# Two gated cross-attention layers and their feed-forward blocks: where the second layer's keys, values and weights are prepared

## The chip, the cores and the metric

One core of one Trainium2 chip runs the whole program. The metric is device time in microseconds (us) of one execution. The engines are PE (TensorE), DVE (VectorE), ACT (ScalarE), POOL (GpSimd) and SP (SyncE, which here issues nearly all transfers).

## The reference

x is 2 x 2048 x 512, the context is 2 x 154 x 512, and everything is float32. With LN a layer norm without parameters, the program computes

```
x += tanh(g_xattn[0]) * attention0(LN(x), ctx, mask)   # q,k,v,o = 512x512 matrices and biases, 16 heads of 32
x += tanh(g_ffn[0])   * (LN(x) @ W[idx] + b[idx])      # "dense": one of 8 matrices, idx = argmax(log_softmax(logits)+gumbel(u))
x += tanh(g_xattn[1]) * attention1(LN(x), ctx)
x += tanh(g_ffn[1])   * quantised_ffn(LN(x))           # 512 -> 2048 -> 512, 8 bit
```

Keys and values have 154 rows per batch. They do not depend on x, so the keys and values of layer 1 can be computed at any time before its attention starts.

## The kernel before, in words

The 4096 rows of x stay in SBUF as 32 tiles of 128 rows (X). The work goes in 8 steps of 512 rows (STEPS, four tiles each; SUB = 4). Every engine has its own program, written out by hand in order, and the engines meet in semaphores.

Float32 products are made in three passes: each operand is split into an upper part (`_hi`, rounded by ACT to fp32r) and a lower part (`_lo`, the rest, made by DVE), and `three_passes` (L940) runs hi*hi, hi*lo and lo*hi. Keys (L991) and values (L999, L1005) are computed in plain float32.

- **Attention of layer l.** `kv(l)` makes keys and values: for each of four groups g, PE multiplies, ACT scales into `k_tmp` (L599) and makes `k_hi` in four pieces of 32 partitions (L604), and DVE makes `k_lo` in four pieces (L797). PE works in two banks and waits for the bank's `a_free`. `prologue(l)` splits the query weights into `wa` and the output weights into `wo`, turns the first 512 normalised rows (XT, four groups, L949) and makes their queries. `units` then runs 8 steps of 16 units; a unit is one group of four heads for 128 rows. Between the units lie events by the table WINDOWS: queries of the step (Q), output of the values (PV), the output rows of the step before (WO at k = 5 to 8), and turning of the next rows (XT). The first step of a layer leaves out what belongs to the step before it, WO among it.
- **Dense.** Each step has eight events, DENSE = OUT 0, XT 0, XT 1, OUT 1, XT 2, XT 3, OUT 2, OUT 3, in four banks. OUT i is the product of 128 turned rows with the dense matrix in `wa`; DVE then adds it to X (`residual`, L732). XT i turns 128 columns of the next step's normalised rows: ACT makes the upper part (L548), DVE the lower one (L724). After XT 3 DVE takes statistics of the tiles two steps ahead (L700), after OUT 2 it aggregates them, POOL makes 1/sqrt (L436, L438), and after OUT 3 DVE normalises them (L713); POOL then adds the bias row to them (L444). Each step begins with PE waiting until all of the step before is free, since `max(n - 3, 0)` counts within a step.
- **Order around the change.** Dense steps 0 to 5 run in a loop; then `kv(1)`; then dense steps 6 and 7; then `prologue(1)`, whose weights come through `raw_a` and `raw_b` (loads in pT and soft) and can be split only once the last dense rows have read `wa`; then layer 1's units.

Of the kernel before, what the change touches and what calls it, by code (L numbers as in the profile page):

```python
# [15 lines left out]
P = 128  # L16
# [114 lines left out]
for l in range(LAYERS):  # L131
# [3 lines left out]
    assert first_tail == [(n, i, u) for n, i, u, _ in carried_from(l, "full")]  # L135
ENDS = [max(EVENTS[l]["end"][0]) for l in range(LAYERS)]
# [6 lines left out]

DENSE = [("OUT", 0), ("XT", 0), ("XT", 1), ("OUT", 1), ("XT", 2), ("XT", 3), ("OUT", 2), ("OUT", 3)]
DENSE_USES = len(DENSE)

# [5 lines left out]
def attention_layers(nc, x, ctxT, mask, gates, cols, rows, weights, W0, logits, u, X, ident, final):  # L152

    ctx = ExitStack()
    with ctx:
# [7 lines left out]
        wa_hi = sb("wa_hi", [P, CH, D], FP32R)  # L163
        wa_lo = sb("wa_lo", [P, CH, D], FP32R)
        wo_hi = sb("wo_hi", [P, CH, D], FP32R)
        wo_lo = sb("wo_lo", [P, CH, D], FP32R)

        k_hi = sb("k_hi", [P, B, CH, HALF], FP32R)
        k_lo = sb("k_lo", [P, B, CH, HALF], FP32R)
# [16 lines left out]
        bk_scaled = sb("bk_scaled", [P, LAYERS, CH], FP32)  # L186
# [22 lines left out]
        zeroed = sem("zeroed")  # L209
        k_lo_zero = sem("k_lo_zero")  # L210
# [12 lines left out]
        pick = sem("pick")  # L223
        split_hi = sem("split_hi")
# [13 lines left out]
        k_tmp_done = sem("k_tmp_done")  # L238
# [20 lines left out]
        k_tmp = kv_spare[:, CH * HALF:(CH + 2) * HALF].rearrange("p (j k) -> p j k", j=2)  # L259
        mask_i = xn[:, 0, 0:HALF].bitcast(I32)  # L260
        mask_f = xn[:, 1, 0:HALF].rearrange("p (b k) -> p b k", b=B)

# [23 lines left out]
        for l in range(LAYERS):  # L286
            part(("kv", l), KV_USES, KV_HIS)
            if l:

                part("dense end", 2 * DENSE_USES - CH, CH)  # L290
# [5 lines left out]
            if l == 0:  # L296
                part("dense", (STEPS - 2) * DENSE_USES, (STEPS - 2) * CH)
# [72 lines left out]
        def _(sp):  # L370
# [8 lines left out]
            def load_qo(l):  # L379

                sp.wait_ge(a_free, at["kv", l][0] + KV_USES)
                load_raw(raw_a, weights[l][0])
                load_raw(raw_b, weights[l][3])

# [30 lines left out]
            load_qo(1)  # L415
            sp.wait_ge(pre_added, 2 * STEPS * SUB)
            sp.dma_start(bo_row[:, :], rows[1].partition_broadcast(P)).then_inc(brow_in, 16)

        @block.gpsimd
        def _(pool):  # L420
            pool.sem_inc(pn_done, CREDIT)
            pool.memset(k_lo[:, :, :, :].bitcast(FP32), 0.0).then_inc(k_lo_zero, 1)
# [51 lines left out]
            def units(l, step, a, h, kind, a_static, b):  # L474
# [9 lines left out]
                for k in ks:  # L484
# [22 lines left out]
            with pool.Fori(0, STEPS - 2) as it:  # L507
                rstd_of(it + (LN_DENSE + 2))
                for s in range(SUB):
                    pre_add(it + (LN_DENSE + 2), (it + 2) * SUB, s)  # L510
# [3 lines left out]
        def _(act):  # L514
# [8 lines left out]
            for l in range(LAYERS):  # L523
                act.activation(bk_scaled[:, l, :], bias_cols[:, 3 * l + 1, :], ACT.Copy, scale=SCALE).then_inc(act_prep, 1)
            act.activation(gate[:, :], gate_raw[:, :], ACT.Tanh).then_inc(act_prep, 1)
            act.wait_ge(zeroed, 1)
            act.wait_ge(act_prep, 3)
# [63 lines left out]
            def kv(l):  # L591
# [3 lines left out]
                for g in range(CH):  # L595
                    act.wait_ge(a_full, a0 + g + 1)
                    if g >= 2:
                        act.wait_ge(a_free, a0 + g - 1)
                    act.activation(k_tmp[:, g % 2, :], work(a0 + g)[:, 0:HALF], ACT.Identity, scale=SCALE,  # L599
                                   bias=bk_scaled[:, l, g:g + 1]).then_inc(k_tmp_done, 1)  # L600
                    act.wait_ge(k_tmp_done, l * CH + g + 1)
                    for h in range(HPG):
                        q = slice(h * HD, (h + 1) * HD)
# [53 lines left out]
        def _(dve):  # L657
# [130 lines left out]
            def kv(l):  # L788
                if l == 0:
                    choice()  # L790
# [988 lines left out]
```

## Time and profile before

| | |
|---|---|
| runs | 1599.12, 1589.15 and 1599.0 us (median 1599.0) |
| the profiled execution | 1588.97 us, span 1587.2 us |
| PE busy | 1339.5 us (84%) |
| DVE busy | 1062.8 us (67%) |
| ACT busy | 896.6 us (56%) |
| POOL busy | 711.3 us (45%) |
| mean granted clock of PE | 0.94 of 2.4 GHz |

Stages of the span: first loads, `kv(0)` and `prologue(0)` until 66.5 us; attention 0 until about 581; dense steps 0 to 5 until 669; `kv(1)` until 701; dense steps 6 and 7 until 726; `prologue(1)` until 748; attention 1 until about 1240; the quantised block until the end. A row of the trace in time order gives the start, the length, engine, line, operation, output and inputs, and in brackets the idle time before it and what ended it; neighbours of one kind are merged (x4 is four instructions).

### The profile page before, as it was taken

The page shows a single profiled execution, that of the slowest core. Times are in us where ns is not written, and L with a number is a line of the kernel's source. Part 1 is how long each engine was busy: PE and PEld are TensorE (multiplying, and loading weights), DVE is VectorE, ACT ScalarE, POOL GpSimd, SP SyncE. Part 2 cuts the span into 40 slices and gives each one's busy share as a digit, 9 for nine tenths or more (in the row PEclk, how much of TensorE's full clock was granted, in tenths as well). Part 3 has the DMA queues.
Part 4 walks back from the last instruction along what each step waited for, and adds up shares of the span by engine and source line. Part 5 has one row for each costly group of instructions (what it writes and reads, how often), then busy time and mean ns, then how long its engine had stood idle before and what let it go on. Part 6 is the DMA issues. An engine that isn't in the chain of part 4 may idle for free. (4 is left out here: it accounts for less than half of the span.)

```text
span 1587.2 us, 24254 instructions
## 1 busy us (share of the span) xinstructions
PE 1339.5 (84%) x7308; PEld 870.6 (55%) x7308; DVE 1062.8 (67%) x1987; ACT 896.6 (56%) x2795; POOL 711.3 (45%) x830
## 2 busy tenths in 40 slices
PE   4679889889899879977798898898896469895998
PEld 2446656566566557755565665665663334442443
DVE  4477778777777747754566666766654557777775
ACT  4266767667667621222666566666564156665873
POOL 1198888788878735411645445445443000004000
PEclk9779999989999989998899999999999689996999
DMA  8100000000000020010000000000000325665782
GB/s 291 53 1 1 1 0 1 1 0 1 1 0 1 33 70 0 0 60 0 1 1 1 0 1 1 1 1 1 0 1 1 140 106 227 253 249 220 307 333 79
DMA packets 31064, 96.86 MB, mean 61 GB/s; under 512 B 3204, under 2 KB 4356, under 8 KB 26884
## 3 DMA queue, kind: packets, MB, share of 16 engines
q1 hardware_dynamic: 30256, 95.66, 15.8%
q8 instruction: 42, 0.69, 0.2%
q14 instruction: 42, 0.34, 0.1%
q10 hardware_dynamic: 724, 0.17, 0.0%
HBM read 58.07 MB, written 37.75 MB: 60 GB/s over the span
## 5 line engine op out<-in xcount | busy, mean ns | idle before, releaser
L452 POOL TENSOR_TENSOR soft<-soft,rec 128x512 f32<-128x512 f32 x256 | 267.8, 1046 | 0.0
L563 ACT ACTIVATE soft<-ps,nmax 128x154 f32<-128x154 f32 x512 | 192.0, 390 | 88.7 <-DVE nmax L754 88.1
L563 ACT ACTIVATE soft<-soft,nmax 128x154 f32<-128x154 f32 x512 | 210.1, 416 | 47.7 <-DVE nmax L754 47.2
L457 POOL TENSOR_TENSOR soft<-soft,mask_add 128x616 f32<-128x616 f32 x128 | 182.6, 1426 | 82.0 <-DVE soft L743 81.0
L450 POOL TENSOR_TENSOR pn_rem<-soft,rec 128x104 f32<-128x104 f32 x256 | 98.1, 383 | 238.2 <-DVE rec L762 237.7
L578 ACT ACTIVATE pT<-ps 128x512 f32<-128x512 f32 x168 | 100.5, 598 | 183.4 <-PE ps L1075 99.5
L444 POOL TENSOR_TENSOR X<-X,bo_row 128x512 f32 (+1 forms) x96 | 121.7, 1286 | 102.5 <-DVE bo_row L689 88.7
L1075 PE MATMUL ps<-ident,soft 128*128 128x128 f32 x1024 | 163.2, 285 | 0.0
L1075 PEld LDWEIGHTS ps<-ident,soft 128*128 128x128 f32 x1024 | 128.3, 148 | 10.2
L743 DVE TENSOR_SCALAR soft<-ps 128x616 f32<-128x616 f32 x128 | 101.4, 792 | 38.7 <-PE ps L960 38.2
L1660 PE MATMUL ps<-xq_t,w_t 128*128 (+1 forms) x512 | 123.9, 392 | 2.9 <-DVE xq_t L1519 2.9
L754 DVE TENSOR_REDUCE nmax<-ps 128x4 f32<-128x616 f32 x128 | 101.3, 792 | 29.8 <-PE ps L960 29.8
L754 DVE TENSOR_REDUCE nmax<-soft 128x4 f32<-128x616 f32 x128 | 100.9, 788 | 29.3 <-POOL soft L457 28.1
L1073 PE MATMUL ps<-ident,pn_rem 128*128 128x128 f32 x256 | 77.0, 301 | 51.0 <-ACT pT L578 24.2
L772 DVE COPY pT<-ps 128x512 f32<-128x512 f32 x88 | 59.8, 680 | 89.1 <-PE ps L1075 89.1
L960 PE MATMUL ps<-k_hi,q_hi 64*128 64x308 f32 x512 | 109.5, 424 | 11.8 <-DVE soft L743 8.1
L732 DVE SCALAR_TENSOR_TENSOR X<-ps,gate,X 128x512 f32 (+1 forms) x96 | 71.7, 747 | 64.9 <-PE ps L940 54.8
L949 PE MATMUL ps<-ident,xn 128*128 128x128 f32 x384 | 63.6, 302 | 58.4 <-DVE xt_lo L724 30.0
L940 PE MATMUL ps<-xt_hi,wa_hi 128*128 128x512 f32 x256 | 108.7, 425 | 3.2 <-DVE xt_lo L724 3.0
L940 PE MATMUL ps<-wo_hi,ot_hi 128*128 128x512 f32 x256 | 106.6, 417 | 3.2 <-DVE ot_lo L726 3.2
L563 ACT ACTIVATION_READ_ACCUMULATOR soft<-ps,nmax 128x1 f32 x512 | 105.3, 206 | 0.0
L940 PE MATMUL ps<-xt_lo,wa_hi 128*128 128x512 f32 x256 | 101.9, 398 | 0.0
(202 smaller groups left out, 3070.6 us busy)
## 6 DMA issues: line engine op xcount, KB each, us to landing
h_spill<-hx SPq DMA_DIRECT2D x56, 512.0 KB, 2.7
xq_t<-h_spill SPq DMA_DIRECT2D x16, 1024.0 KB, 7.1
raw<-h_spill SPq DMA_DIRECT2D x12, 1024.0 KB, 6.6
raw<-w SPq DMA_DIRECT2D x8, 1024.0 KB, 6.0
out<-X SPq DMA_DIRECT2D x8, 1024.0 KB, 4.7
X<-x_in SPq DMA_DIRECT2D x1, 5120.0 KB, 28.3
pT<-WkT SPq DMA_DIRECT2D x2, 1024.0 KB, 6.8
soft<-WvT SPq DMA_DIRECT2D x2, 1024.0 KB, 10.4
```

What stands on the lines that cost most here:

```text
L444: pool.tensor_tensor(tile_of(n + s), tile_of(n + s), bo_row[:, :], ALU.add).then_inc(pre_added, 1)
L450: pool.tensor_tensor(pn_rem[:, slot, :].rearrange("p (h k) -> p h k", h=HPG)[:, :, 0:REM], pr[:, slot, :, P:KEYS], r.broadcast_to([P, HPG, ...
L452: pool.tensor_tensor(pr[:, slot, :, 0:P], pr[:, slot, :, 0:P], r.broadcast_to([P, HPG, P]), ALU.mult).then_inc(pn_done, 1)
L457: pool.tensor_tensor(pr[:, slot, :, :], pr[:, slot, :, :], mask_add[:, b, None, :].broadcast_to([P, HPG, KEYS]), ALU.add).then_inc(masked, 1)
L563: i = act.activation(pr[:, k % PR_BUFS, h, :], src, ACT.Exp, bias=nmax[:, k % 2, h:h + 1], accum_out=rsum[:, k % PR_BUFS, h:h + 1])
L578: act.activation(pT[:, 0:HPG, (t % SUB) * P:(t % SUB + 1) * P], PTM.rearrange("p (h q) -> p h q", h=HPG), ACT.Copy).then_inc(ptm_out, 1)
L743: dve.tensor_scalar(pr[:, k % PR_BUFS, :, :].rearrange("p (a h) k -> p a (h k)", a=2), score_banks(k), CLAMP, -CLAMP, ALU.min, ALU.max).th ...
L754: dve.tensor_reduce(to, src, axis=AX.X, op=ALU.max, negate=True).then_inc(max_done, 1)
L940: last = nc.tensor.matmul(out, w, m, start=(j == 0), stop=(j == n - 1))
L960: i = nc.tensor.matmul(score_bank(2 * k + half), w[rows, g, q], m[rows, b, g, :], start=(j == 0), stop=(j == len(passes) - 1))
L1075: i = nc.tensor.transpose(PTM[:, h * P:(h + 1) * P], pr[:, t % PR_BUFS, h, 0:P], ident[:, :])
L1660: last = nc.tensor.matmul(ps[:, bank, :], w1_t[:, c, f * P:(f + 1) * P], flat(xq_t[:, bass.ds(step, 1), c, :]), start=(c == 0), stop=(c == ...
```

## The change

1. The keys and values of layer 1 are no longer a block of their own. Dense steps 1 to 4 each hold one group of keys between OUT 1 and XT 2, and steps 5 and 6 one batch of values (V, VR) there. For these keys DVE scales from the bank into `k_raw` with two instructions over all 128 partitions (a scale of zero fills the other half with zeros, so the memsets of `k_hi` and `k_lo` are gone), ACT makes `k_hi` in one instruction, POOL `k_lo` in one.
2. `kv(0)` uses the same layout: ACT scales twice and makes `k_hi` in one instruction, DVE `k_lo` in one.
3. The dense steps are written out without a loop. PE's wait for a bank counts over all of them, so a step no longer waits for the whole step before.
4. The rows of dense step 7 (OUT 0 to 3) run as the WO events of layer 1's first attention step.
5. The weights change places: layer 1's query weights go into `wo`, loaded at the start of dense and split after step 1 (ACT L695, POOL L494); its output weights go into `wa`, loaded when the last dense rows are free and split at the end of the first attention step (ACT at k = 14, POOL at k = 15).

```diff
-    EVENTS.append({"first": select(window, lambda n, i: of_before(l, n, i)),
+    EVENTS.append({"first": select(window, lambda n, i: of_before(l, n, i) and not (l and n == "WO")),
...
+BESIDE = {g + 1: [("K", g)] for g in range(CH)}
+BESIDE.update({CH + 1 + b: [("V", b), ("VR", b)] for b in range(B)})
+DENSE_EVENTS, DENSE_USES = [], 0
+for step in range(STEPS - 1):
+    events = DENSE[:4] + BESIDE.get(step, []) + DENSE[4:]
+    DENSE_EVENTS.append([(kind, i, DENSE_USES + n) for n, (kind, i) in enumerate(events)])
+    DENSE_USES += len(events)
...
+        w_query = (wa_hi, wa_lo), (wo_hi, wo_lo)
+        w_out = (wo_hi, wo_lo), (wa_hi, wa_lo)
...
-            load_qo(1)
+            sp.wait_ge(a_free, at["dense"][0])
+            sp.dma_start(wo_raw[:, :, :], weights[1][0].rearrange("(c p) n -> p c n", p=P)).then_inc(wq_in, 16)
...
+            sp.wait_ge(a_free, at["first", 1][0] + use_of(1, "first", "WO", 3) + 1)
+            sp.dma_start(wa_raw[:, :, :], weights[1][3].rearrange("(c p) n -> p c n", p=P)).then_inc(wo_in, 16)
...
+            def lower_of(arrived, upper, dst, raw, hi, done):
+                pool.wait_ge(arrived, 16)
+                pool.wait_ge(upper, 1)
+                pool.tensor_tensor(dst[:, :, :], raw[:, :, :], hi[:, :, :].bitcast(FP32), ALU.subtract).then_inc(done, 1)
...
+                    if k == UNITS - 1 and (l, kind) == (1, "first"):
+                        lower_of(wo_in, wo_hi_done, wa_lo, wa_raw, wa_hi, wo_lo_done)
...
-                    act.activation(k_tmp[:, g % 2, :], work(a0 + g)[:, 0:HALF], ACT.Identity, scale=SCALE,
-                                   bias=bk_scaled[:, l, g:g + 1]).then_inc(k_tmp_done, 1)
-                    act.wait_ge(k_tmp_done, l * CH + g + 1)
-                    for h in range(HPG):
...
+                    for j in range(2):
+                        i = act.activation(k_raw[:, :, g, j * KEYS:(j + 1) * KEYS], by_batch(work(a0 + g)), ACT.Identity,
+                                           scale=k_scale[:, j:j + 1], bias=bk_scaled[:, l, j, g:g + 1])
+                    i.then_inc(k_raw_done, 1)
+                    act.wait_ge(k_raw_done, g + 1)
+                    i = act.activation(k_hi[:, :, g, :], k_raw[:, :, g, :], ACT.Copy)
...
+                    if kind == "XT":
+                        upper(a0 + n, dense_bank(n), bufs[(step + 1) % 2][:, i, :])
+                    elif kind == "K":
+                        act.wait_ge(a_free, a0 + n + 1)
+                        act.activation(k_hi[:, :, i, :], k_raw[:, :, i, :], ACT.Copy).then_inc(k_hi_done, 1)
...
+                    elif kind == "K":
+                        dve.wait_ge(a_full, a0 + n + 1)
+                        for j in range(2):
+                            e = dve.tensor_scalar(k_raw[:, :, i, j * KEYS:(j + 1) * KEYS], by_batch(dense_bank(n)),
+                                                  k_scale[:, j:j + 1], bk_scaled[:, 1, j, i:i + 1], ALU.mult, ALU.add)
+                        e.then_inc(a_free, 1)
...
-                    pe.wait_ge(a_free, a + max(n - 3, 0))
+                    pe.wait_ge(a_free, a0 + max(n - 3, 0))
```

On ACT, in the dense part, the upper parts of the turned rows (`xt_hi`, `ot_hi`) stand alone before; the piece below is of the kernel before, from the end of the dense loop through `kv(1)`, steps 6 and 7 and the first of `prologue(1)`.

```order
L599 ACTIVATE kv_spare<-ps,bk_scaled 128x308 [waits a_free,a_full]
L604 ACTIVATE k_hi<-kv_spare 32x2x154 [waits k_tmp_done]
L604 ACTIVATE k_hi<-kv_spare 32x2x154 x3
L548 ACTIVATE ot_hi<-ps 128x512 [waits a_full] x4
L543 ACTIVATE wa_hi<-pT 128x2048 [waits raw_in,a_full]
L548 ACTIVATE xt_hi<-ps 128x512 [waits a_full] x4
```

In the kernel after, on ACT, dense steps 0 to 2 read so:

```order
L592 ACTIVATE ot_hi<-ps 128x512 [waits a_full] x4
L592 ACTIVATE xt_hi<-ps 128x512 [waits a_full] x2
L692 ACTIVATE k_hi<-k_raw 128x2x308 [waits a_free]
L592 ACTIVATE xt_hi<-ps 128x512 [waits a_full] x2
L695 ACTIVATE wo_hi<-wo_raw 128x2048 [waits wq_in]
L592 ACTIVATE ot_hi<-ps 128x512 [waits a_full] x2
L692 ACTIVATE k_hi<-k_raw 128x2x308 [waits a_free]
```

An instruction that waits for `a_free`, so for DVE, now stands ahead of the upper parts of XT 2 and XT 3.

On DVE, in the kernel after, dense step 1 from XT 0 to its normalised rows (L763; `residual` is L782, the lower parts L774):

```order
L774 TENSOR_TENSOR xt_lo<-ps,xt_hi 128x512 [waits hi_done] x2
L782 SCALAR_TENSOR_TENSOR X<-ps,gate,X 128x512 [waits pre_added,a_full]
L965 TENSOR_SCALAR k_raw<-ps,k_scale,bk_scaled 128x2x154 [waits a_full]
L965 TENSOR_SCALAR k_raw<-ps,k_scale,bk_scaled 128x2x154
L774 TENSOR_TENSOR xt_lo<-ps,xt_hi 128x512 [waits hi_done] x2
L750 BN_STATS stats<-X 128x6 x4
L782 SCALAR_TENSOR_TENSOR X<-ps,gate,X 128x512 [waits pre_added,a_full]
L755 MEMSET vareps 128x4 [waits stats_done]
L757 BN_AGGR meanvar<-stats 128x2 x4
L782 SCALAR_TENSOR_TENSOR X<-ps,gate,X 128x512 [waits pre_added,a_full]
L763 TENSOR_SCALAR xn<-X,meanvar,rstd 128x512 [waits rstd_done]
```

The two L965 are new; the others stood there before in the same order.

On POOL, in the kernel after, from the bias rows after dense step 1 (L475) on:

```order
L475 TENSOR_TENSOR X<-X,bo_row 128x512 [waits xn_ready]
L475 TENSOR_TENSOR X<-X,bo_row 128x512 x3
L494 TENSOR_TENSOR wo_lo<-wo_raw,wo_hi 128x2048 [waits wq_hi_done,wq_in]
L555 TENSOR_TENSOR k_lo<-k_raw,k_hi 128x2x308 [waits k_hi_done]
L467 TENSOR_TENSOR vareps<-vareps,meanvar 128x4 [waits aggr_done]
```

L494 and L555 are new between the bias rows of one step and the 1/sqrt of the next.

## Rows read from the trace of the kernel before

**Rows 1.** Time stretches: length, busy us of PE, PEld, DVE, ACT, POOL (instructions), clock, DMA, GB/s.
```profile
669.25:701.01 31.76, 23.05 (x113) 14.27 (x111) 16.56 (x31) 9.39 (x20) 6.29 (x5) 0.89 0.00 1
758.86:813.61 54.75, 46.92 (x281) 30.19 (x281) 32.46 (x67) 37.42 (x150) 28.37 (x38) 0.91 0.00 1
813.61:873.02 59.41, 54.12 (x330) 37.06 (x329) 41.43 (x86) 37.84 (x150) 29.54 (x41) 1.00 0.00 1
```

**Rows 2.** PE in time order: one dense step, from XT 0 to the next XT 0.
```profile
602.96 1.03 PE L949 MATMUL ps<-ident,xn 128*128 128x128 f32 x8
...
606.57 1.04 PE L949 MATMUL ps<-ident,xn 128*128 128x128 f32 x8
...
612.71 0.39 PE L940 MATMUL ps<-wa_hi,ot_lo 128*128 128x512 f32 x1
614.15 0.50 PE L940 MATMUL ps<-wa_hi,xt_hi 128*128 128x512 f32 x1 [1.05 <-DVE X L732]
...
617.05 1.03 PE L949 MATMUL ps<-ident,xn 128*128 128x128 f32 x8
```

**Rows 3.** DVE in time order: the same dense step.
```profile
607.84 1.29 DVE L724 TENSOR_TENSOR xt_lo<-ps,xt_hi 128x512 fp32r<-128x512 f32 x2
609.05 2.46 DVE L700 BATCH_NORM_STATS2 stats<-X 128x6 f32 x4
611.42 0.73 DVE L732 SCALAR_TENSOR_TENSOR X<-ps,gate,X 128x512 f32 x1
...
614.01 1.91 DVE L713 TENSOR_SCALAR xn<-X,meanvar,rstd 128x512 f32 x4
```

**Rows 4.** ACT in time order: upper parts of XT 2 and XT 3 in that step.
```profile
607.21 1.09 ACT L548 ACTIVATE xt_hi<-ps 128x512 fp32r<-128x512 f32 x2 [2.53 <-PE ps L949]
```

**Rows 5.** POOL in time order: the same dense step.
```profile
612.82 1.02 POOL L438 TENSOR_TENSOR rstd<-vareps,neg_half 128x4 f32<-128x4 f32 x1
616.13 5.03 POOL L444 TENSOR_TENSOR X<-X,bo_row 128x512 f32 x4 [2.29 <-DVE xn L713]
```

**Rows 6.** PE in time order: keys and values of layer 1, and what follows.
```profile
669.25 4.31 PE L991 MATMUL ps<-kv_spare,pT 128*128 128x308 f32 x16
...
687.66 3.70 PE L999 MATMUL ps<-soft,kv_spare 128*128 128x512 f32 x8 [2.28 <-DVE k_lo L797]
691.29 2.44 PE L1005 MATMUL ps<-soft,kv_spare 128*26 128x128 f32 x32
...
701.01 0.50 PE L940 MATMUL ps<-wa_hi,xt_hi 128*128 128x512 f32 x1 [1.28 <-DVE v_rem L807]
```

**Rows 7.** PE in time order: from the last dense rows to layer 1's first queries.
```profile
725.85 0.60 PE L949 MATMUL ps<-ident,xn 128*128 128x128 f32 x4
...
731.01 1.94 PE L949 MATMUL ps<-ident,xn 128*128 128x128 f32 x8 [3.50 <-DVE xt_lo L724]
734.46 0.76 PE L940 MATMUL ps<-xt_hi,wa_hi 128*128 128x512 f32 x1 [1.50 <-DVE xt_lo L724]
```

**Rows 8.** ACT in time order: a weight's upper part, and the keys of layer 0.
```profile
21.40 0.49 ACT L599 ACTIVATE kv_spare<-ps,bk_scaled 128x308 f32<-128x308 f32 x1
21.92 1.87 ACT L604 ACTIVATE k_hi<-kv_spare 32x308 fp32r<-32x308 f32 x4
...
726.05 1.91 ACT L543 ACTIVATE wa_hi<-pT 128x2048 fp32r<-128x2048 f32 x1 [16.86 <-PE ps L940]
```

**Rows 9.** PE in time order: keys and values of layer 0.
```profile
25.80 4.78 PE L991 MATMUL ps<-kv_spare,pT 128*128 128x308 f32 x16 [3.05 <-DVE k_lo L797]
32.60 3.70 PE L999 MATMUL ps<-soft,kv_spare 128*128 128x512 f32 x8 [2.02 <-DVE k_lo L797]
```

**Rows 10.** Costliest groups (busy, mean ns | idle before): an instruction of 616 elements on DVE.
```profile
L743 DVE TENSOR_SCALAR soft<-ps 128x616 f32<-128x616 f32 x128 | 101.4, 792 | 38.7 <-PE ps L960 38.2
```

**Rows 11.** All engines in time order, around 760 us.
```profile
760.17 1.04 POOL L452 TENSOR_TENSOR soft<-soft,rec 128x512 f32<-128x512 f32 x1
...
760.35 1.14 DVE L713 TENSOR_SCALAR xn<-X,meanvar,rstd 128x512 f32<-128x512 f32 x1
```

More of the change, by code:

```diff
@@ L135, with use_of_dense @@
     assert first_tail == [(n, i, u) for n, i, u, _ in carried_from(l, "full")]
+def use_of_dense(step, kind, i):
+    return next(n for k, j, n in DENSE_EVENTS[step] if (k, j) == (kind, i))
 ENDS = [max(EVENTS[l]["end"][0]) for l in range(LAYERS)]
@@ L506, in _ @@
                 pre_add(LN_DENSE + 1, SUB, s)
[L507 to L510, printed above, removed]
+            for step in range(STEPS - 1):
+                if step < STEPS - 2:
+                    rstd_of(step + (LN_DENSE + 2))
+                    for s in range(SUB):
+                        pre_add(step + (LN_DENSE + 2), (step + 2) * SUB, s)
+                if step == 1:
+                    lower_of(wq_in, wq_hi_done, wo_lo, wo_raw, wo_hi, wq_lo_done)
+                for kind, g, _ in DENSE_EVENTS[step]:
+                    if kind == "K":
+                        pool.wait_ge(k_hi_done, g + 1)
+                        pool.tensor_tensor(k_lo[:, :, g, :], k_raw[:, :, g, :], k_hi[:, :, g, :].bitcast(FP32),
+                                           ALU.subtract).then_inc(k_lo_done, 1)
             layer_program(pool, 1, lambda l: None, prologue, units)
@@ L927, in _ @@
+                    if (kind, i) == ("XT", 3):
+                        statistics(tile, range(SUB))
+                    elif (kind, i) == ("OUT", 2):
+                        aggregates(ln)
+                    elif (kind, i) == ("OUT", 3):
+                        normalised(ln, tile, range(SUB))
             layer_program(dve, 1, kv, prologue, units)
@@ L963, in scores, with queries @@
                             i.then_inc(s_full, 1)
[L965 removed]
+            def queries(l, bank, m):
                 ms = slice(m * P, (m + 1) * P)
[L967 removed]
+                w_hi, w_lo = w_query[l]
+                three_passes(work(bank), [((w_hi[:, c, ms], w_lo[:, c, ms]), (xt_hi[:, c, :], xt_lo[:, c, :]))
                                           for c in range(CH)]).then_inc(a_full, 1)
@@ L1027, in units @@
                 before, now, _ = b
-                if kind == "full" and now == 0:
-                    pe.wait_ge(split_lo, 3 * l + 2)
                 for k in ks:
@@ L1053, in units @@
                         bank = a_static + use
-                        if name == "WO":
-                            out_rows(work(bank), i, ot_hi, ot_lo, wo_hi, wo_lo)
+                        if name == "WO" and kind == "first":
+                            out_rows(work(bank), i, ot_hi, ot_lo, wa_hi, wa_lo)
+                        elif name == "WO":
+                            if i == 0 and now == 0 and l:
+                                pe.wait_ge(wo_lo_done, 1)
+                            elif i == 0 and now == 0:
+                                pe.wait_ge(split_lo, 2)
+                            out_rows(work(bank), i, ot_hi, ot_lo, *w_out[l])
                         elif name == "XT":
```

247 lines of the change are left out of this document (127 added, 120 removed).

## The prediction

> **What bounds the kernel now.** I read the page first (PE is busy most of the span), then the timeline of each engine over the part that the change touches, then busy time by stretches. From the last attention-0 rows to the first scores of attention 1 the path runs through PE, and I look at where PE stands still.
>
> A dense step takes 617.05 - 602.96 = 14.09 us on PE [rows 2]. PE's last matmul of the step starts at 612.71 and the next step's first at 614.15, after 1.05 us idle: it waits until DVE has added OUT 3, and has nothing to do in that time. DVE's chain in the same step is lower parts (607.84), statistics (609.05, 2.46 us), OUT 2 (611.42), POOL's 1/sqrt (612.82 to 613.84), normalised rows (614.01 to 615.92) [rows 3, 5]. So the next XT 0 could start at about 616.05, 1.0 us ahead of where it does.
>
> Keys and values of layer 1 take 31.76 us, at a granted clock of 0.89 [rows 1]. Two groups of keys took 4.31 us at the full clock, of which about 0.1 overlaps what follows, so 2.1 each; a batch of values takes 691.29 - 687.66 = 3.63 and then 2.44, less the same overlap, so 6.0 [rows 6]: 4 x 2.1 + 2 x 6.0 = 20.4 us of PE work. The other 11.4 us is waiting for `k_lo` and `v_rem` in two banks, and a slower clock behind it.
>
> From the last dense rows the turn to attention 1 is serial: XT 0 at 725.85, then 3.50 us of waiting for lower parts that stand on DVE behind `wa_lo`, which waits for `wa_hi` on ACT (726.05, 1.91 us), and the first query at 734.46 [rows 7, 8]. The first attention step runs 54.75 us from its 1/sqrt to the next one's, the second 59.41, with clocks 0.91 and 1.00 [rows 1]; the second holds the four WO rows and the first does not.
>
> **The change, part by part.**
>
> *Dense step 0* keeps its length to XT 0 of step 1, except that the wait at its end shrinks: XT 0 of step 1 at 602.96 - 1.0 = 601.95.
>
> *Key steps (1 to 4).* The new chain decides, not PE. Let T be the end of the keys' matmuls, which is also the start of XT 2; it lies XT 0 and 1, OUT 1 (606.57 - 602.96 = 3.6) and 2.1 us after XT 0 = 5.7. DVE starts on the bank at T + 0.25. Its two instructions of 308 elements cost about half of the 0.79 us of one with 616 each, with some fixed part 0.45 [rows 10]; done at T + 1.15. ACT waits for that, although XT 2 has been turned, and then makes `k_hi`: 616 elements, between the 0.55 of 512 [rows 4] and the 1.91 of 2048 [rows 8], so 0.65, until T + 1.9. Then come the upper parts (2 x 0.55) and DVE's lower parts; the last is done at T + 3.75. Before, it was done at 609.13 = T + 2.55, with T = 606.57 [rows 2, 3]. So statistics, OUT 2, aggregates, 1/sqrt and normalised rows are 1.2 us later: normalised from T + 8.7 (before 614.01 = T + 7.45) until T + 10.55, next XT 0 at T + 10.65. A key step is 5.7 + 10.65 = 16.4 us. PE's own work would be 13.1 + 2.1 = 15.2, so PE idles about 1.5 us in each. Four: 65.6.
>
> *Value steps (5, 6).* ACT has no part in them. DVE's copies (at most the 1.28 us that PE waited for the last of them [rows 6]) end about when the upper parts are there, so T + 7.4 stays, with T 3.6 + 6.0 = 9.6 after XT 0, and the next XT 0 at T + 9.4: 19.0 us. Two: 38.0. Step 6 ends in the prologue's XT 0, which needs the same chain.
>
> *Turn.* That XT 0 comes at 601.95 + 65.6 + 38.0 = 705.5, and before at 725.85; the rows of step 7 no longer lie ahead of it. The weights were split long before, so only upper and lower part of two banks lie between: XT 2 at + 2.05, then 3.45 as between 731.01 and 734.46 [rows 7]; first query at 711.0. **Gain up to here 734.46 - 711.0 = 23.5 us.** `wo_hi` and `wo_lo` no longer stand between the queries: 0.2.
>
> *Step 7's rows in attention 1.* The nearest row is the second step, which holds the same events: 59.41 - 54.75 = 4.65 us [rows 1]. Bounds: 4.65, and 10.9, all of the PE time of the rows (four times 2.73). I take 4.65, since PE idled 54.75 - 46.92 = 7.8 us there, partly at the lower clock, and more work keeps it busier.
>
> *Weights for the output.* ACT gets 1.91 us at k = 14; the exponentials of unit 15 and DVE's copies queue behind it. POOL gets one subtraction of 2048 elements at k = 15: four of 512 take 5.03 [rows 5], so 4.2 to 5.0. Behind it stand normalise of unit 16 and the last bias row; PE needs them three units later, about 11 us. Cost 0 to 4, I take 0.8. The load (1 MB) has six units, some 22 us.
>
> *POOL in dense.* In step 2 it has the bias rows (5.03, from XT 0 on), the subtraction of `wo_lo` (up to 5.0) and `k_lo` (616 elements, up to 1.5) [rows 5]: done 11.5 us after XT 0. The 1/sqrt is wanted 612.82 - 602.96 = 9.9 us after XT 0 today, and with 2.1 of keys and 1.2 of delay 13.1. Hidden by 1.5 us; later steps have more. If that cover is gone, each us over it comes once.
>
> *Layer 0's keys.* ACT now has 2 x 0.5 and 0.65 instead of 0.49 + 1.87, DVE one instruction of 616 elements, 0.75, instead of four small ones that ended 2.0 us after ACT's (21.92 + 1.87 to 25.80); ACT still starts at 21.40 [rows 8, 9]. PE's third group starts at 24.0 instead of 25.80, `k_lo` of it is there at 28.95, and the values start at 29.05 instead of 32.60 [rows 9]: gain 3.5, bounds 2 and 4.5. The rest of the prologue follows PE, so it keeps this.
>
> **Sum.** 1588.97 - 23.5 - 0.2 - 3.5 + 4.65 + 0.8 = **1567.2 us** for an execution like the profiled one. The four executions known lie in pairs, 1588.97 and 1589.15, 1599.0 and 1599.12; the median shown is of the upper pair. I don't know what makes the 10 us, and the changed kernel's median may lie on either. I forecast 1570, nearer to the sum.
>
> **A rule weighed against a row.** DVE's normalising instruction takes 0.48 (a quarter of 1.91) in dense [rows 3], but 1.14 us at 760.35, while a POOL instruction begun at 760.17 ran until 761.21 [rows 11]: it ended 0.28 us after POOL did. The Trainium skill (SBUF — State Buffer, "Who interferes with whom") says that DVE and GpSimd share one pair of ports as an exclusive lock, held for a whole instruction. By this row the long subtraction on POOL could hold the normalised rows back by up to its own 5.0 us; by my times it ends 10 us after XT 0 and they begin 14.4 after it. That is rival C.
>
> **Rivals.**
> A. *ACT's wait is hidden.* If `k_hi` goes before XT 2's upper part is wanted, a key step is 15.2 us and PE never waits long: 4 x 1.2 = 4.8 less, 1562.4. For it: PE's modelled ends. Against it: the order of ACT's queue. 0.12.
> B. *The moved rows are not absorbed*, 10.9 instead of 4.65: 1573.5. For it: attention steps hold PE 54.12 of 59.41 us [rows 1]. 0.12.
> C. *POOL and DVE collide* at the normalised rows of step 2: plus 5.0, 1572.2. 0.03.
> D. *The clock falls in the key steps.* Eight transposes took 1.94 us behind a wait of 3.50, against 1.04 [rows 2, 7]; that is 1.2 GHz against 2.4. If each of the four waits of 1.5 us had such a stretch of about 2 us of extra time behind it: plus 8, 1575.2. Against it: behind the 1.05 us waits the full clock stayed, and PE is busy 90% of a key step. 0.08.
> E. *Slower.* The clock stays at 1.2 GHz through layer 1's first attention step. It was 0.91 there on the mean [rows 1]; about 43 us of full-clock work and 10.9 of moved rows would take 54 us more than at 2.4 GHz; less the 59.41 - 54.12 = 5.3 of idle time, plus 48.6, 1616. It decides from 22 us of work at the lower clock on. The Trainium skill (TensorE: Matmul & The Clock Gate, "Part 1: The HAM clock gate") has the throttled clock as the default that activity releases. Against E: the change makes PE busier there. 0.02.
> F. *The change does little*: other waits give back all but 15 us, by several of these at once. 0.05.
>
> **How the numbers follow.** The forecast's own case has 0.58. With the 10 us between the pairs, its sum reaches from 1567 to 1577; A ends at 1562, less 4 for smaller costs; B, C, D at their upper pair at 1583 to 1585. Range 1557 to 1582. A measurement tells about 1% from no change, here 16 us: faster than 1583 are the forecast, A, C and most of B and D, 0.91; within 1% 0.07; slower 0.02.
>
> **What would show it.** In the changed profile: XT 0 to XT 0 of 16.4 us in steps 1 to 4 and 19.0 in step 5; in key steps PE waiting about 1.5 us ahead of the transposes for the normalised rows; ACT's `k_hi` ahead of two upper parts; first query 23.5 + 3.5 us earlier than 734.46, so near 707.5; 1/sqrt to 1/sqrt near 59.4 in attention 1's first step; values of layer 0 near 29. The prediction is wrong if key steps lie near 15.2 or 18, if the first attention step is over 62, or if the clock shows 0.5 in the dense part.

## The result and the profile after

| | before | after |
|---|---|---|
| median of the first comparison | 1596.05 us (1589.15 to 1599.12, 4 executions) | 1575.51 us (1574.9 to 1578.38, 4 executions) |
| the profiled execution | 1588.97 us, span 1587.2 us | 1575.85 us, span 1574.1 us |
| mean of many executions | 1593.5 us (the 41 beside the experiments) | 1576.4 us (these 4 and 6 more, a2) |
| PE busy | 1339.5 us | 1339.8 us |

The ratio is 0.9881, with a 95% interval from 0.9842 to 0.992. The interval leaves out 1. By the means the change makes the kernel about 17 us faster, and PE does as much work as before: what went is waiting.

PE in time order shows the key steps and the turn. A start, a length, the instruction, and in brackets the idle time before it.

```profile
603.44 1.06 PE L1000 MATMUL ps<-ident,xn 128*128 128x128 f32 x8 [0.91 <-DVE xn L763]
...
619.86 1.06 PE L1000 MATMUL ps<-ident,xn 128*128 128x128 f32 x8 [1.43 <-DVE xn L763]
...
636.27 1.06 PE L1000 MATMUL ps<-ident,xn 128*128 128x128 f32 x8 [1.43 <-DVE xn L763]
...
669.10 1.06 PE L1000 MATMUL ps<-ident,xn 128*128 128x128 f32 x8 [1.43 <-DVE xn L763]
...
707.07 1.35 PE L1000 MATMUL ps<-ident,xn 128*128 128x128 f32 x8 [2.85 <-DVE xn L763]
709.11 1.97 PE L1000 MATMUL ps<-ident,xn 128*128 128x128 f32 x8 [0.69 <-DVE xt_lo L774]
712.58 0.76 PE L991 MATMUL ps<-xt_hi,wo_hi 128*128 128x512 f32 x1 [1.50 <-DVE xt_lo L774]
```

Key steps are 16.41 us apart, where a plain step took 14.09 [rows 2]; the two value steps take (707.07 - 669.10) / 2 = 18.99 each. The first query comes 5.51 us after the last XT 0; the 3.50 us wait of [rows 7] is gone, though PE still waits 2.85 us for the normalised rows ahead of that XT 0.

DVE and ACT in key step 1 show what the bracket "1.43 <-DVE xn" stands for.

```profile
609.39 1.10 DVE L965 TENSOR_SCALAR k_raw<-ps,k_scale,bk_scaled 128x308 f32<-128x308 f32 x2 [1.32 <-PE ps L1038]
611.76 1.29 DVE L774 TENSOR_TENSOR xt_lo<-ps,xt_hi 128x512 fp32r<-128x512 f32 x2 [1.27 <-ACT xt_hi L592]
612.97 2.46 DVE L750 BATCH_NORM_STATS2 stats<-X 128x6 f32<-128x512 f32 x4
...
617.80 1.92 DVE L763 TENSOR_SCALAR xn<-X,meanvar,rstd 128x512 f32<-128x512 f32 x4 [0.78 <-POOL rstd L469]
```

```profile
610.53 0.72 ACT L692 ACTIVATE k_hi<-k_raw 128x616 fp32r<-128x616 f32 x1 [5.34 <-DVE k_raw L965]
611.16 1.07 ACT L592 ACTIVATE xt_hi<-ps 128x512 fp32r<-128x512 f32 x2
612.11 1.92 ACT L695 ACTIVATE wo_hi<-wo_raw 128x2048 fp32r<-128x2048 f32 x1
```

ACT stands idle for 5.34 us until DVE has the scaled keys, makes `k_hi`, and only then the upper parts, although PE had turned XT 2 (started at 609.19) by then. DVE in turn waits 1.27 us for the upper parts. Each engine waits for the other once, and the normalised rows end 1.43 us after PE has run out of work.

Time stretches of PE (length, busy, clock, DMA) for the kernel before. The first is the dense stage, from XT 0 of step 1's rows to the first query; then to the first 1/sqrt of attention 1; its first step; its next steps; and from the last 1/sqrt to the end.

```profile
587.23:734.46 147.23, 127.00 (x613) 0.95 0.05 16
734.46:758.86 24.40, 19.23 (x86) 0.78 0.00 1
...
813.61:1153.40 339.79, 309.85 (x1863) 0.99 0.00 1
1153.40:1587.00 433.60, 351.02 (x1707) 0.91 0.45 175
```

The first step itself is the second row of [rows 1]. The same five stretches of the kernel after:

```profile
589.66:712.58 122.92, 111.08 (x564) 0.98 0.01 3
712.58:737.35 24.77, 19.34 (x86) 0.78 0.00 0
737.35:796.89 59.54, 54.51 (x329) 0.99 0.05 19
796.89:1137.32 340.43, 309.78 (x1863) 0.99 0.00 1
1137.32:1574.00 436.68, 354.99 (x1707) 0.90 0.45 174
```

The dense stage gains 24.3 us, the first step gives 4.8 back, and the last stretch, whose instructions the change does not touch, is 3.1 longer at a lower clock. Ahead of all this, XT 0 comes at 589.66 where it came at 587.23, though the first 1/sqrt of attention 0 is earlier (89.0, before 91.7): attention 0's last stretch, also untouched, took 72.3 us at a clock of 0.81, and before 66.7 at 0.90. The stretch before, then after, with the same 269 matmuls:

```profile
517.49:584.20 66.71, 52.10 (x269) 0.90 0.18 61
```

```profile
514.29:586.55 72.26, 57.20 (x269) 0.81 0.20 63
```

So the 13.1 us between the two profiled spans are fewer than the kernel gains. That the clock's low stretches, not the program, make this difference is tested below.

### The profile page after: what moved, and what is told of

It is laid out like the page before. It is cut to its first block and busy times, and to the rows that moved or that the text cites. A ratio compares the mean times of both kernels' runs of the same rounds, so it can differ in the third digit from the quotient of the medians.

```text
span 1574.1 us, 24010 instructions
## 1 busy us (share of the span) xinstructions
PE 1339.8 (85%) x7308; PEld 870.8 (55%) x7308; DVE 1046.7 (66%) x1973; ACT 887.5 (56%) x2769; POOL 724.3 (46%) x835
## 5 line engine op out<-in xcount | busy, mean ns | idle before, releaser
L475 POOL TENSOR_TENSOR X<-X,bo_row 128x512 f32<-128x512 f32 (+1 forms) x96 | 121.9, 1288 | 85.8 <-DVE bo_row L739 73.6
L782 DVE SCALAR_TENSOR_TENSOR X<-ps,gate,X 128x512 f32<-128x512 f32 (+1 forms) x96 | 71.5, 745 | 46.2 <-PE ps L991 43.9
L1623 DVE TENSOR_REDUCE h_max<-hx 128x1024 f32 (+1 forms) x58 | 70.0, 1216 | 42.4 <-ACT hx L1496 42.0
L607 ACT ACTIVATION_READ_ACCUMULATOR soft<-soft,nmax 128x1 f32 x512 | 97.7, 191 | 0.0
L1141 PEld LDWEIGHTS ps<-ident,pn_rem 128*128 128x128 f32 x256 | 36.7, 143 | 106.9 <-issue 54.2
```

The source lines that it names most:

```text
L475: pool.tensor_tensor(tile_of(n + s), tile_of(n + s), bo_row[:, :], ALU.add).then_inc(pre_added, 1)
L607: i = act.activation(pr[:, k % PR_BUFS, h, :], src, ACT.Exp, bias=nmax[:, k % 2, h:h + 1], accum_out=rsum[:, k % PR_BUFS, h:h + 1])
L1141: nc.tensor.transpose(PTR[:, s * P:(s + 1) * P], pn_rem[:, t % PR_BUFS, :], ident[:, :])
```

## The experiments

All edits are to the kernel after. Each comparison has executions of the kernel before beside it; its median was 1592.8 us in the first (e1, e2, e3, e8), 1592.1 in the second (b1, e4, e5, e6), 1594.3 in the third (a2, b2, e9). Executions of one kernel scatter by 10 us and more, and a median of 4 moves by some us, so differences of a few us are read from the stages of the profile, and the median only confirms them.

### Is it ACT's wait that makes a key step 16.4? (e1_khi_last)

```diff
-                    elif kind == "K":
-                        act.wait_ge(a_free, a0 + n + 1)
-                        act.activation(k_hi[:, :, i, :], ...)
+                    if (kind, i) == ("XT", 3) and 1 <= step <= CH:
+                        g = step - 1
+                        act.wait_ge(a_free, a0 + use_of_dense(step, "K", g) + 1)
+                        act.activation(k_hi[:, :, g, :], ...)
```

> The changed kernel with one move: in dense steps 1 to 4 ACT makes k_hi after the upper parts of XT 2 and XT 3 instead of ahead of them. My theory (ACT's wait for DVE delays the lower parts, and by them statistics, 1/sqrt and normalised rows): a key step, XT 0 to XT 0, falls from 16.4 to about 15.3 us, and the dense stage (XT 0 of step 0 to the first query of layer 1, 122.9 us in the changed kernel) to about 118.5. The rival (DVE's two key instructions of 1.10 us are what delays the chain) leaves it at 16.3 and the stage at 122.5. In the total 4.4 us may drown in the clock's scatter.

Measured: median 1571.8 us (ratio 0.9861, 0.981 to 0.9912). PE's transposes in time order:

```profile
602.61 1.06 PE L1001 MATMUL ps<-ident,xn 128*128 128x128 f32 x8 [0.92 <-DVE xn L764]
...
617.71 1.06 PE L1001 MATMUL ps<-ident,xn 128*128 128x128 f32 x8
...
632.80 1.06 PE L1001 MATMUL ps<-ident,xn 128*128 128x128 f32 x8
```

A key step is 15.1 us and has no wait in front of its XT 0; the dense stage is 117.4 instead of 122.9, so the order of one ACT instruction cost 5.5 us. The mean is 4 lower too (1576.4 to 1572.2), but its four executions lie between 1566.8 and 1578.4, so the time alone would not show it; its first attention step is 60.8 instead of 59.5, and its last stretch from the last 1/sqrt on 439.9 instead of 436.8, untouched again.

### What does the freed bank wait bring? (e2_barrier)

```diff
-                            pe.wait_ge(a_free, a0 + use_of_dense(step - 1, "XT", 3) + 1)
+                            pe.wait_ge(a_free, a0 + n)
```

> The changed kernel with the old barrier: at each dense step's start PE waits until all of the step before is free. If the normalised rows decide in key steps, those stay at 16.4 to 16.5 us, and only steps 0 and 5 grow by about 1.0 each: dense stage 122.9 to about 125. The rival (the barrier's removal is worth 1 us in every step) gives about 129.

Measured: median 1581.77 us (10 executions, ratio 0.9924, 0.9898 to 0.9949); dense stage 124.7. The old wait is back at the start of each step, ahead of its OUT 0, until DVE has added OUT 3 of the step before:

```profile
617.98 0.47 PE L991 MATMUL ps<-wa_hi,xt_hi 128*128 128x512 f32 x1 [1.45 <-DVE X L782]
...
620.83 1.03 PE L1000 MATMUL ps<-ident,xn 128*128 128x128 f32 x8
```

The wait in front of XT 0 is gone in exchange: the key step is 620.83 - 604.32 = 16.51, against 16.41. PE waits about 1.45 us per key step in either kernel, since DVE's normalised rows come when they come; the bank wait is not what decides. In the stage it is worth 1.8 us. On the mean e2 is 4.3 slower than the kernel after, at a clock of 0.933 on the mean against 0.936. In its profile the first attention step took 62.9 us, where it was 59.5; the last section puts about 1 us on each 0.001 of clock, which would make up the rest, but no run shows that the bank wait has nothing to do with it.

### Are step 7's rows cheaper in attention 1? (e3_rows_back)

```diff
-    EVENTS.append({"first": select(window, lambda n, i: of_before(l, n, i) and not (l and n == "WO")),
+    EVENTS.append({"first": select(window, lambda n, i: of_before(l, n, i)),
...
+DENSE_EVENTS.append([("OUT", i, DENSE_USES + i) for i in range(SUB)])
+DENSE_USES += SUB
...
-            sp.wait_ge(a_free, at["first", 1][0] + use_of(1, "first", "WO", 3) + 1)
+            sp.wait_ge(a_free, at["prologue", 1][0])
```

> The changed kernel with step 7's rows back in the dense part, ahead of the prologue. They take 10.9 us of PE there, of which 2.85 fill the wait for the normalised rows, and the first attention step of layer 1 falls from 59.5 back to about 54.8. Dense stage 122.9 + 8.1 = 131; net about 3.3 us longer. The rival (the move is worth the full 10.9) gives a net of 8 to 11.

Measured: median 1575.92 us (4 executions, ratio 0.9889, 0.9833 to 0.9945). Time stretches, from the first query on:

```profile
718.94:741.18 22.24, 17.11 (x86) 0.85 0.02 6
741.18:796.24 55.06, 47.09 (x281) 0.90 0.00 1
```

The first step is back at 55.1, as before the change, and the dense stage is 131.35, 8.4 longer. So the four rows cost 8.4 us behind dense step 6 and 4.5 among the units of the first step, 3.9 less, if the profiled execution of the kernel after is taken. But the stretch from the first query to the first 1/sqrt of attention 1 took 22.2 us in e3 and 24.8 there, and in two other profiles with the moved rows the first step took 64.4 and 64.5 (last table below). From XT 0 of dense step 0 to the end of attention 1's first step e3 takes 208.65 us, the kernel after 207.23 and 211.99 in its two profiles and e6 209.65. The means (1574.8 for e3, 1576.4 for the kernel after) do not favour the move either. That moving the rows saves anything is thus not shown.

### Taking DVE's layer norm out of the end of the step (e8_early)

On top of e1, statistics and aggregates stand ahead of OUT 1, and the normalised rows right behind XT 3's lower part:

```diff
-                    if (kind, i) == ("XT", 3):
+                    if (kind, i) == ("XT", 1):
                         statistics(tile, range(SUB))
-                    elif (kind, i) == ("OUT", 2):
                         aggregates(ln)
-                    elif (kind, i) == ("OUT", 3):
+                    elif (kind, i) == ("XT", 3):
                         normalised(ln, tile, range(SUB))
```

> The changed kernel with k_hi last as in e1, statistics and aggregates right behind XT 1's lower part, and normalised rows right behind XT 3's lower part, in every dense step. If DVE's order is what makes PE wait in the dense part, PE then works through: key step about 14.8 us, value step about 18.6, and the prologue's XT 0 stands right behind OUT 3 (2.85 us of waiting gone): dense stage about 112.5, 10 us shorter than in the changed kernel, and a total near 1565. The rival (POOL's bias rows and subtractions, or the shared ports, then delay DVE's normalised rows) leaves it above 118.

Measured: median 1570.36 us (4 executions, 1560.69 to 1573.86; ratio 0.9842, 0.9783 to 0.9902). DVE in time order in key step 2, whose XT 0 starts at 620.24:

```profile
622.71 2.46 DVE L751 BATCH_NORM_STATS2 stats<-X 128x6 f32<-128x512 f32 x4
...
626.14 1.10 DVE L966 TENSOR_SCALAR k_raw<-ps,k_scale,bk_scaled 128x308 f32<-128x308 f32 x2
627.20 1.29 DVE L775 TENSOR_TENSOR ot_lo<-ps,ot_hi 128x512 fp32r<-128x512 f32 x2
628.40 1.91 DVE L764 TENSOR_SCALAR xn<-X,meanvar,rstd 128x512 f32<-128x512 f32 x4
```

The rows are there at 630.31, 4.7 us ahead of the next XT 0 (635.01); a key step is 14.8 and the dense stage 113.1. The next wait is the 3.28 us ahead of the stage's first XT 0, for the layer norm that stands in one piece behind the last rows of attention 0.

### That last wait (e9_early_turn)

On top of e8:

```diff
+                    if (l, kind, k) == (0, "end", UNITS + 1):
+                        statistics(SUB, range(SUB))
+                        aggregates(LN_DENSE + 1)
                     if (l, kind, k) == (0, "end", ENDS[0] - 1):
                         lower_of_weights(...)
+                        dve.wait_ge(split_lo, 3)
+                        normalised(LN_DENSE + 1, SUB, range(SUB))
...
-            layer_norm(LN_DENSE + 1, SUB)
```

> On top of the earlier layer norms of e8: the layer norm of dense step 0 is taken apart too. Its statistics and aggregates are issued in attention 0's drain, and its normalised rows right behind the lower parts of the dense weights, so DVE has them before TensorE has finished the last output rows. Theory 1 (TensorE's wait of about 3.3 us ahead of the first transpose of dense step 0 is DVE's layer norm issued too late): that wait falls below 0.5 us, the stretch from attention 0's last reciprocal root to the first query of layer 1 gets 3 us shorter than in e8, and the median lies at 1566 to 1568, under both kernels. Theory 2 (that wait stands for something else, the last output rows' bank or the row sum itself): the wait stays at 2 us or more and the median is e8's 1570. A loss would come if the statistics, placed in the drain, hold up the transposed row sums that the last output rows need.

Measured: median 1560.98 us (6 executions, 1558.34 to 1563.92; ratio 0.9787, 0.9754 to 0.982), under both kernels. PE in time order:

```profile
577.84 0.39 PE L995 MATMUL ps<-wa_hi,xt_lo 128*128 128x512 f32 x1
578.08 1.03 PE L1004 MATMUL ps<-ident,xn 128*128 128x128 f32 x8
```

No wait is left ahead of this XT 0. From the dense matrix's first product to the first query are 689.69 - 575.23 = 114.5 us, in e8 704.36 - 584.99 = 119.4: 4.9 less, of which 3.3 are the wait itself and 1.1 lie in the dense step behind it (XT 0 to XT 0, 12.68 instead of 13.76). The mean is 7.7 us under e8's, at a clock of 0.938 against 0.9355, so some of that is the clock's.

### The parts taken to cost little (e4_old_kv0, e5_no_split)

e4 gives layer 0's keys their old form: one activation per group and four pieces of 32 partitions on ACT and on DVE.

```diff
-                    for j in range(2):
-                        i = act.activation(k_raw[:, :, g, j * KEYS:(j + 1) * KEYS], ...)
+                    act.activation(k_tmp[:, g % 2, :], work(a0 + g)[:, 0:HALF], ...)
+                    for h in range(HPG):
+                        q = slice(h * HD, (h + 1) * HD)
+                        i = act.activation(k_hi[q, :, g, ...], k_tmp[q, g % 2, :], ...)
```

> The changed kernel with layer 0's keys made as before (k_tmp, four pieces of 32 partitions on ACT and on DVE, memsets of k_hi and k_lo). The values of layer 0 then start 3.4 us after where they stand against the first keys in the changed kernel (13.55 us behind them now, 16.9 then). If that saving lasts through attention 0, the total grows by 3.4 us but for the clock's scatter; the rival (it is lost to the next wait within attention 0) shows the same first 1/sqrt of attention 0 at 89.0 us.

Measured: median 1578.99 us (10 executions, ratio 0.9902, 0.9871 to 0.9933), 2.5 above the kernel after on the mean. PE in e4, then in the kernel after:

```profile
16.74 6.62 PE L1053 MATMUL ps<-kv_spare,pT 128*128 128x308 f32 x16 [16.74 <-DMA soft<-WvT]
26.87 6.11 PE L1053 MATMUL ps<-kv_spare,pT 128*128 128x308 f32 x16 [3.51 <-DVE k_lo L869]
34.65 3.70 PE L1059 MATMUL ps<-soft,kv_spare 128*128 128x512 f32 x8 [1.67 <-DVE k_lo L869]
```

```profile
16.35 7.00 PE L1038 MATMUL ps<-kv_spare,pT 128*128 128x308 f32 x16 [16.35 <-DMA soft<-WvT]
24.78 4.41 PE L1038 MATMUL ps<-kv_spare,pT 128*128 128x308 f32 x16 [1.44 <-DVE k_lo L855]
29.90 3.70 PE L1044 MATMUL ps<-soft,kv_spare 128*128 128x512 f32 x8 [0.71 <-DVE k_lo L855]
```

Counted from the first keys, the values start 4.4 us later in e4. That is more than the 3.4 expected. The first 1/sqrt of attention 0 follows: 93.0 in e4, 89.0 and 88.2 in two profiles of the kernel after, and 87.8 to 89.8 in the other seven that keep the new form. What the first stage gains is carried on to there.

e5 drops the second weight's load and split; layer 1's output rows then use the dense weights, so that part of the computation is changed.

```diff
-            sp.wait_ge(a_free, at["first", 1][0] + use_of(1, "first", "WO", 3) + 1)
-            sp.dma_start(wa_raw[:, :, :], ...).then_inc(wo_in, 16)
...
-                        lower_of(wo_in, wo_hi_done, wa_lo, wa_raw, wa_hi, wo_lo_done)
...
-                        act.activation(wa_hi[:, :, :], wa_raw[:, :, :], ACT.Copy).then_inc(wo_hi_done, 1)
```

> The changed kernel without layer 1's output weights: their load, ACT's 1.90 us and POOL's 4.60 us at the end of the first attention step are left out, and the rows are made with the dense weights. If these cost nothing (PE's waits in the trace name neither), the first attention step and the second stay at 59.5 and 59.4 us; the rival (0.8 us, as I had priced it, or up to 4) shows them shorter by that much in sum, at the same clock.

Measured: median 1573.92 us (4 executions, ratio 0.9886, 0.9833 to 0.9938); the first step of attention 1, where the split lies, is

```profile
734.20:793.72 59.52, 54.50 (x329) 0.99 0.00 1
```

59.52 against 59.54 with it, at the same clock. The transfer, ACT's 1.90 us and POOL's 4.60 us cost nothing there.

### Where the other microseconds go (b1_before_again, e6_delay1, a2_after_again, b2_before_again2)

e6 is the kernel after with one memset more on DVE ahead of layer 0's keys, and the other three are the two kernels unedited.

```diff
                 choice()
+                for spare in (ot_lo, xt_lo)[:1]:
+                    dve.memset(spare[:, :, :].bitcast(FP32), 0.0)
```

> The kernel before, once more, for a second trace. In the first, attention 0's last stretch (1/sqrt of its last step to the first 1/sqrt of the dense part) took 66.7 us at a clock of 0.90, in the five traces of kernels with the change 70.7 to 72.3 at 0.81 to 0.83, with the same instructions. If this is the clock's scatter, a second trace may show anything from 66 to 73. If the change makes it (rival), it shows 66.7 again. The stages of dense (147.2 from XT 0 to the first query) and first attention step (54.8) should repeat to within 1 us.

> The changed kernel with one extra DVE memset (2048 elements, about 1.8 us) ahead of layer 0's lower keys. If the clock's pattern is fixed to the program, a shift of the start by 1 to 2 us changes which waits fall into it, and all runs move together, by up to 6 us either way, with attention 0's last stretch near another value than 72. If the pattern is independent of the program's start, the four runs scatter over some 8 us around a median about 1.5 us above the changed kernel's 1575.5.

> The changed kernel once more, unedited, timed more often beside the kernel before. Theory 1 (the work gained is 17 to 19 us, and the scatter of single executions goes with the granted clock): the median lies at 1574 to 1577 and the ratio at 0.987 to 0.990. In its profile the dense stage is again 122.9, the first step of attention 1 again 59.5 at a full clock (or 64 with the faster queries in front of it), and the last stretch of attention 0 lies between 66.7 and 72.8. Theory 2 (the changed kernel systematically gets less clock in attention 0's last stretch): that stretch is again 71 to 73 here, while the kernel before, looked at once more beside it, shows 67 to 68.

> The kernel before, looked at a third time. Theory 1 (scatter by the clock): attention 0's last stretch can lie anywhere from 66.7 to 73 and follows its granted clock (0.90 gave 66.7, 0.81 gave 72.3). Theory 2 (the kernel before keeps more clock there than the changed one): it is 66 to 69 once more. In either case the dense stage is 147.0 to 147.3 and the first step of attention 1 is 54.8 to 55.1.

Measured: b1 1587.45 us and b2 1594.14 us (one execution each); e6 median 1577.54 us (8 executions, ratio 0.9908, 0.9882 to 0.9935); a2 median 1576.79 us (6 executions, 1572.02 to 1580.52, ratio 0.9886, 0.9851 to 0.992). e6's eight executions spread over 7.4 us around a mean 2.0 above the kernel after's, with 1.8 us put in: the times do not move together by more than the shift. From the profiles, in us:

| | attention 0, last stretch (clock) | dense stage | attention 1, first step | last 1/sqrt to end |
|---|---|---|---|---|
| before | 66.7 (0.90) | 147.2 | 54.8 | 433.8 |
| before, b1 | 68.4 (0.88) | 147.0 | 55.0 | 433.9 |
| before, b2 | 69.8 (0.85) | 147.0 | 55.0 | 433.7 |
| after | 72.3 (0.81) | 122.9 | 59.5 | 436.8 |
| after, a2 | 66.4 (0.90) | 123.7 | 64.4 | 436.6 |
| e6 | 70.7 (0.83) | 122.9 | 64.5 | 433.7 |

Attention 0's last stretch goes from 66.4 to 72.3 and follows its granted clock; the kernel after shows both ends of that, so the 5.6 us that the first pair of profiles seemed to lose there is scatter. For attention 0 as a whole, from its first 1/sqrt to the dense part's, the profiles do not say so clearly: 492.5, 487.9 and 494.8 us before, 497.5 and 493.6 after, 496.4 in e6, on instructions that the change does not touch. Whether the change costs a few us there stays open. The first step of attention 1 is not 59.5 in every execution. Time stretches of a2, from the first query on:

```profile
708.69:732.60 23.91, 18.92 (x86) 0.79 0.00 0
732.60:796.98 64.38, 59.35 (x329) 0.89 0.05 17
796.98:1138.27 341.29, 311.28 (x1863) 0.98 0.00 1
1138.27:1574.90 436.63, 352.05 (x1679) 0.90 0.45 174
```

The same 329 matmuls took 59.35 us at a clock of 0.89, where they took 54.51 at 0.99: another 4.8 us for the same program. Without the moved rows this step is 54.8 to 55.1 in four profiles (the kernel before three times, and e3), at a clock of 0.90 to 0.91; so at a like clock, 0.89, the rows add 9.4 us, and only with the clock at 0.99 no more than 4.8. And the end of attention 1 differs in the second 40 us behind the last 1/sqrt. That piece in the kernel before and in the kernel after:

```profile
1193.40:1233.40 40.00, 27.76 (x144) 0.91 0.00 1
```

```profile
1177.30:1217.30 40.00, 28.58 (x131) 0.79 0.00 1
```

It is 0.91 in before and b2 (0.87 in b1), 0.79 in after and a2, but 0.91 again in e6, which has the program of the kernel after and a different start. What decides there is thus not the work. The same shows over all profiles: from the last 1/sqrt to the end took 433.7 to 434.1 us in six (the kernel before three times, e2, e3, e6) and 436.3 to 442.8 in the other seven, all with the change. What sets where the low clock falls stays open.

## Why the prediction was right, and where it missed

The median of 1575.5 lies in the range, 5.5 above the forecast of 1570. By its own steps:

- **Dense step 0.** Forecast as 14.7 us up to XT 0 of step 1, measured 603.44 - 589.66 = 13.8. Here the clock differs: the first two rounds of transposes lie 5.3 us apart in all three profiles of the kernel before and in a2, where the lower clock still holds, and 3.66 in the profiled execution of the kernel after. In a2 the step takes 599.61 - 584.99 = 14.6, so like beside like the wait shrank by 1.1, as said.
- **Key steps.** 16.4 forecast, 16.4 measured, with the chain as described: T, the start of XT 2, is 609.19; DVE's copies end at 610.49, T + 1.3 and not T + 1.15, `k_hi` takes 0.72 and not 0.65, normalised rows start at T + 8.6 (8.7 forecast). PE waits 1.43 (1.5 forecast). e1 showed that the wait is ACT's order, the point on which rival A was judged, and that a step without it is 15.1 (15.2 named). PE's own work was taken a little too high: e8's key steps are 14.8.
- **Value steps and turn.** 19.0 and 5.5 forecast; 18.99 and 5.51 measured. From XT 0 of step 1 to the first query it was 109.1 in both. The gain of the stage is 24.3 in the profiled pair and 23.3 in a2 against b2, 23.5 forecast. The first query itself did not come near 707.5 in the profiled execution but at 712.58, since the low clock had held attention 0 back; in a2 it came at 708.69.
- **Between the queries.** 0.2 us of gain forecast, none measured (24.40 to 24.77).
- **Moved rows.** +4.65 forecast, +4.8 measured in the profiled execution; e3 gives 4.5. But a2 and e6 show 64.4 and 64.5, +9.4, at a clock of 0.89. By the prediction's own sign, "if the first attention step is over 62", this step of it was wrong in these two executions. The 4.65 was the difference of two rows at different clocks, 0.91 and 1.00, so it took for granted that the clock would rise with the work. PE's idle time in the step fell from 7.8 to 5.0 us in both profiles of the kernel after: of the 10.9 us of moved rows only 2.8 were taken in by waiting. The rest of what was saved in the profiled execution is the clock's, 0.99 where it had been 0.91, and that was luck: in a2 it was 0.89, and the step came near rival B's size. This term of the sum was too small, by 4.8 in such an execution.
- **The output weights.** 0.8 forecast, 0.0 by e5. POOL in dense is hidden as said; in the profile its 1/sqrt is in time.
- **Layer 0's keys.** 3.5 forecast. Counted from the first keys, 3.4 in the profiled pair; the values start at 29.90 and not near 29, since the transfer in front landed 0.7 later. In b1 and b2 the old form took 18.5 us from the first keys to the values, where the profiled execution took 16.9, so against them the gain is 5.0, over the bound of 4.5.
- **POOL and DVE (rival C).** It did not happen. POOL in time order, then DVE beside it, in key step 2:

```profile
624.78 4.58 POOL L494 TENSOR_TENSOR wo_lo<-wo_raw,wo_hi 128x2048 fp32r<-128x2048 f32 x1
629.33 1.52 POOL L555 TENSOR_TENSOR k_lo<-k_raw,k_hi 128x616 fp32r<-128x616 f32 x1
```

```profile
625.80 1.11 DVE L965 TENSOR_SCALAR k_raw<-ps,k_scale,bk_scaled 128x308 f32<-128x308 f32 x2 [1.33 <-PE ps L1038]
628.17 1.29 DVE L774 TENSOR_TENSOR ot_lo<-ps,ot_hi 128x512 fp32r<-128x512 f32 x2 [1.27 <-ACT ot_hi L592]
629.38 2.46 DVE L750 BATCH_NORM_STATS2 stats<-X 128x6 f32<-128x512 f32 x4
...
634.21 1.91 DVE L763 TENSOR_SCALAR xn<-X,meanvar,rstd 128x512 f32<-128x512 f32 x4 [0.78 <-POOL rstd L469]
```

The long subtraction ends at 629.36, before the normalised rows as forecast, and none of the three DVE groups that ran beside POOL is longer than without it (1.10, 1.29 and 2.46 in key step 1). In key step 1 POOL was idle from 608.40 to 616.46. The Trainium skill (SBUF — State Buffer, "Who interferes with whom") has the shared port pair as an exclusive lock, but lets a DVE instruction with at most one SBUF input, outside the two-port modes, run without it. These three groups have at most one operand of full width in SBUF, and this trace shows no hold on them. DVE's TENSOR_SCALAR from SBUF, the one of [rows 11], was held again in attention 1 (1.23 us at 798.55, beside a POOL instruction of 1.05 us begun at 798.45). It was not beside the long POOL subtraction in key step 2, nor in e8, where POOL's 1/sqrt still stands between them, so whether it would be held for so long stays untested.

- **The clock.** Rival D looked for it in the key steps, where the clock stayed full. It fell elsewhere: in the moved rows' step in some executions, and in the last stretch (+3.1 in both profiles of the kernel after). On the mean the gain is 1593.5 - 1576.4 = 17.1 us, where the sum had 21.8. The missing 4.7 have about the size of these two together (3.1, and 4.8 in one profile of two), but attention 0 as a whole scatters as much, so how they divide is not shown.
- **The two levels of executions.** The step that failed is in "How the numbers follow": four executions that "lie in pairs", with a median on either of two levels. 41 executions of the kernel before fill the range from 1585.3 to 1604.3. The sum was worked from 1588.97, one of the faster ones; from the mean of 1593.5 it would have given 1571.7. The fast execution that it was worked from accounts for 4.5 us, and 4.7 more are missing, most likely by the low stretches of the clock; that is why the result lies above the sum. The forecast of 1570, 2.8 above the sum, left room for only part of it. That the median still fell into the range owes to the width that the supposed pairs had given it.

## What to carry to other kernels

When work is put between steps, follow each engine's queue in order and ask which instruction waits for another engine ahead of one whose input is already there: here one ACT instruction placed two positions too early cost 5.5 us, and the figure could be worked out to 0.1 us per step from rows of the kernel before. When a wait falls, look at once for the next late thing: taking DVE's layer norm apart gained another 4.3 us in the stage (e8) and 4.9 at the turn ahead of it (e9), and the best version is 33 us under the kernel before. Judge a gain of a few us by the stage in the profile and not by a pair of medians, and work a sum from the mean of many executions, since the one profiled can be a fast one. And when a cost is taken as the difference of two rows, look at the clock of both: here the moved rows cost 4.8 or 9.4 us with it.

## What the runs showed of the hardware

One program on one core scatters by 19 us, without a break between levels: 41 executions of the kernel before went from 1585.31 us at a mean granted clock of 0.944 to 1604.32 us at 0.927, on a line of about 1.05 us per 0.001 of clock. The scatter comes in pieces of some us that fall on different stretches of the same work: 66.4 to 72.3 us for attention 0's last stretch at clocks of 0.90 to 0.81, 59.5 or 64.4 for attention 1's first step at 0.99 or 0.89. The Trainium skill (TensorE: Matmul & The Clock Gate, "Part 1: The HAM clock gate") has the throttled clock as the default that activity releases; here the same 329 matmuls, issued in the same order, got different clocks in different executions, so PE's own program does not settle it alone.

POOL's subtraction of 2048 elements per partition took 4.58 us (2.2 ns per element), and DVE's 2.28 us in e9; ACT's copy of 616 elements took 0.72 and of 2048 elements 1.92 us. The lower part of one weight thus takes twice as long on POOL, and costs nothing there as long as nobody waits for POOL (e5).
